# Dividing PSUM banks between two producers of an attention stage: three and three, or four and two

### What does this kernel compute?

```python
alibi = jnp.minimum(idx[None, :] - idx[:, None], 0).astype(jnp.float32)
bias = slopes[:, None, None] * alibi
scores = jnp.einsum('bhtd,bhsd->bhts', q, k) * scale + bias[None]
w = jax.nn.softmax(scores, axis=-1)
y = jnp.einsum('bhts,bhsd->bhtd', w, v)
```

### What was edited?

Of the eight PSUM banks, three held max products and three held scores; one collected the values and one served transposes and projections. Now four hold max products (banks 0 to 3) and two hold scores (banks 4 and 5); the values' bank moves from 3 to 6. The waits follow: a max product pair waits for the maxima up to the fourth before its second product instead of the third, and a score product for the second exponential before its own instead of the third. A fourth buffer takes the reduction's elementwise output (`masked`). No product, reduction or exponential is added or removed, and the order of steps is the same. The max products in the embedding stage use the four banks too.

```diff
-        masked = [tk(f"masked{i}", [P, T], BF16) for i in range(3)]
+        masked = [tk(f"masked{i}", [P, T], BF16) for i in range(4)]
...
-        psS = bank[0:3]
+        psS = bank[0:4]
...
-                pe.matmul(psS[(k + side) % 3][:, :], q_stack[deep, g, pair, t * P:(t + 1) * P],
+                pe.matmul(psS[(k + side) % 4][:, :], q_stack[deep, g, pair, t * P:(t + 1) * P],
                           k_stack[deep, g, pair, :], start=True, stop=True).then_inc(s_full.sem, 1)
...
-            dve.tensor_tensor_reduce(masked[k % 3][:, :], psS[k % 3][:, :], rel[:, first:first + T],
+            dve.tensor_tensor_reduce(masked[k % 4][:, :], psS[k % 4][:, :], rel[:, first:first + T],
...
-                                max_products(pe, 0, n, n, 3)
+                                max_products(pe, 0, n, n, 4)
...
-        psO, psP, psM = bank[3], bank[4:7], bank[7]
+        psO, psP, psM = bank[6], bank[4:6], bank[7]
...
-        def since(k):
-
-            return min(k + 1, 3)
+        def since(k, banks):
+
+            return min(k + 1, banks)
...
-                            max_products(pe, b, n, k, since(k + 1))
+                            max_products(pe, b, n, k, since(k + 1, 4))
...
-                            banks = [psP[(2 * k + i) % 3] for i in range(2)]
+                            banks = psP
...
-                                        pe.wait_ge(p_done.sem, p_done.at(b, 2 * n + side - since(2 * k + side)))
+                                        pe.wait_ge(p_done.sem, p_done.at(b, 2 * n + side - since(2 * k + side, 2)))
...
-                                act.activation(probs[n // GH % 2][:, hd, n % 2, :], psP[(2 * k + i) % 3][:, :],
+                                act.activation(probs[n // GH % 2][:, hd, n % 2, :], psP[i][:, :],
```

### What did one profiled run look like?

One profiled execution on the slowest core, in us unless ns is written; L12 is line 12 of the kernel. 1 busy time (PEld: TensorE's weight loads), 2 busy tenths in 40 slices (PEclk: granted clock), 3 DMA queues, 4 the chain that ended last, 5 costly groups with the idle time before them and its releaser, 6 DMA issues. The chain is left out here.

```text
span 716.5 us, 12917 instructions
## 1 busy us (share of the span) xinstructions
PE 580.3 (81%) x3869; PEld 394.2 (55%) x3869; DVE 408.9 (57%) x1042; ACT 316.7 (44%) x564; POOL 254.4 (36%) x214
## 2 busy tenths in 40 slices
PE   2899998488788887988888886319889889899892
PEld 2899996233234433443334423207778778778782
DVE  4645556667767666756676613204666666666632
ACT  2243442247656555654675363204434334334340
POOL 0354534200002050024202133523477384494533
PEclk9999999759989779985898589558999999999997
DMA  8766577501221113112310000420444445535122
GB/s 260 204 208 206 177 220 222 206 2 33 61 79 43 46 61 92 42 44 79 95 46 29 4 29 19 135 93 1 131 116 99 140 70 137 161 66 139 45 31 29
DMA packets 49137, 69.82 MB, mean 97 GB/s; under 512 B 7608, under 2 KB 32915, under 8 KB 49104
## 3 DMA queue, kind: packets, MB, share of 16 engines
q1 hardware_dynamic: 38064, 53.13, 24.6%
q0 software_dynamic: 6288, 7.77, 6.7%
q10 hardware_dynamic: 4752, 8.52, 3.3%
HBM read 46.10 MB, written 23.72 MB: 97 GB/s over the span
## 5 line engine op out<-in xcount | busy, mean ns | idle before, releaser
L289 DVE CUSTOM_DVE_ANT_0 masked<-bank,rel 128x512 bf16<-128x512 f32 x256 | 167.1, 688 | 77.1 <-PE bank L280 70.3
L970 ACT ACTIVATE probs<-bank 128x512 f32<-128x512 f32 x256 | 138.8, 594 | 104.2 <-PE bank L878 103.4
L1370 DVE TENSOR_TENSOR hidden<-act_raw,hidden 128x512 fp32r<-128x512 f32 x64 | 84.0, 1323 | 79.3 <-ACT hidden L1339 79.3
L280 PE MATMUL bank<-stacks 54*128 54x512 f32 x256 | 73.4, 570 | 38.0 <-DVE top_score L289 31.3
L1331 ACT ACTIVATE act_raw<-bank,b1T 128x512 f32<-128x512 f32 x64 | 43.8, 689 | 112.2 <-DVE hidden L1370 86.1
L1419 POOL DMA_INDIRECT out_dram<-given,taken x32 | 57.0, 1782 | 89.3 <-DVE given L1383 82.0
L280 PEld LDWEIGHTS bank<-stacks 54*128 54x128 f32 x256 | 27.2, 208 | 108.6 <-DVE top_score L289 78.7
L891 PE MATMUL bank<-probs,v_aug 128*32 128x512 f32 x512 | 81.1, 712 | 0.1
L878 PE MATMUL bank<-stacks 56*128 56x512 f32 x256 | 70.6, 543 | 0.0
L1152 POOL TENSOR_TENSOR m_rows<-m_raw,m_rows 4x512 fp32r<-4x512 f32 x16 | 20.2, 1264 | 140.4 <-ACT m_raw L961 140.4
L1180 POOL DMA_INDIRECT slots<-rows,slot_at x32 | 31.8, 994 | 59.7 <-DVE slot_at L1061 51.1
(11 more groups left out here) (164 smaller groups left out, 1240.6 us busy)
## 6 DMA issues: line engine op xcount, KB each, us to landing
stacks<-parts SPq DMA_DIRECT2D x192, 64.0 KB, 2.1
x_tiles_in<-in_x_dram SPq DMA_DIRECT2D x16, 512.0 KB, 4.9
parts<-qk_part ACTq DMA_DIRECT2D x32, 256.0 KB, 2.4
x_tiles_in<-in_L_ffn_W_dram SPq DMA_DIRECT2D x8, 1024.0 KB, 5.0
h_and_ln<-in_L_ffn_W_dram SPq DMA_DIRECT2D x8, 1024.0 KB, 7.5
slots<-empty SPq DMA_DIRECT2D x8, 520.0 KB, 6.0
taken<-slots SPq DMA_DIRECT2D x8, 520.0 KB, 3.7
out_dram<-h SPq DMA_DIRECT2D x8, 256.0 KB, 2.2
```

Of the source, the lines that this page charges most:

```text
L280: pe.matmul(psS[(k + side) % 3][:, :], q_stack[deep, g, pair, t * P:(t + 1) * P], k_stack[deep, g, pair, :], start=True, stop=True).then_i ...
L289: dve.tensor_tensor_reduce(masked[k % 3][:, :], psS[k % 3][:, :], rel[:, first:first + T], 1.0, LOWEST, ALU.add, ALU.max, top_score[g % 2] ...
L970: act.activation(probs[n // GH % 2][:, hd, n % 2, :], psP[(2 * k + i) % 3][:, :], ACT.Exp, scale=slope[g * GH + hd]).then_inc(p_done.sem, 1)
L1370: dve.tensor_tensor(hidden[1][:, k, :], act_raw[k % 2][:, :], hidden[0][:, k, :], ALU.subtract).then_inc(h_low.sem, 1)
```

### What were the times without the change?

| | before |
|---|---|
| median of three runs (lowest to highest) | 718.06 us (716.81 to 718.87) |
| the profiled execution's own time | 718.27 us |
| its span in the trace | 716.5 us |
| TensorE matmul (PE) busy | 580.3 us, 81% of the span |
| VectorE (DVE) busy | 408.9 us, 57% |
| ScalarE (ACT) busy | 316.7 us, 44% |
| mean granted clock of TensorE | 0.885 of full |
| stretch 270 to 345 us (attention): PE, DVE, ACT busy | 64.97, 48.01, 42.18 us; clock 0.82 |
| stretch 345 to 410 us (attention): PE, DVE, ACT busy | 56.50, 43.72, 37.42 us; clock 0.83 |

### What did the forecast say?

The prediction took TensorE, busiest and working in order, to bound the attention stage: 718 us less 25 us of maxima waits plus 44 us of exponential waits gave 737 us, between 717 and 756 us.

### Did it help?

Run time went up by 1.1%.

| | before | after |
|---|---|---|
| median (seven runs each) | 716.81 us (711.87 to 718.87) | 724.61 us (722.40 to 727.45) |
| ratio, 95% interval | | 1.0113 [1.0078, 1.0149] |
| span in the trace | 716.5 us | 722.2 us |
| first, last pair of key products (L878) starts at | 146.59, 434.29 us | 144.03, 440.06 us |

The change makes the kernel slower by 7.8 us, 1.1%. The stage from the first to the last key product is longer by 8.3 us (296.0 against 287.7 us); the work ahead of it ends 2.6 us earlier, and the experts behind it take what they took.

What follows compares the result with a forecast made beforehand.

Steps and rivals of the forecast that it cites:

- The removed term: Attention stage, max products (L280): they now need only maxima up to two pairs back, hiding 25 us of waits.
- The added term: Attention stage, two score banks: bias products wait for the preceding pair's exponentials; 64 steps at 0.65 us, plus 2 us.
- all of it lies on TensorE's in-order path: Attention stage: removed 25 us and added 44 us both count fully, since TensorE's in-order path ends the stage.
- The other side of the forecast: Side work and slower clock already part most steps: new waits 19 us, old 29 us gone, 708 us; chance faster 0.14.

### Why was the prediction wrong in size?

The forecast was slower by 19 us, from 25 us of waits removed and 44 us added, all of it on TensorE's in-order path. The direction was right; the measured cost was 7.8 us, 724.61 against 716.81 us.

**The main cause of the slowdown: with two score banks, a score pair waits for both exponentials of the pair just before it.** With that wait alone put into the kernel before, all banks in their old places and number, the kernel took 726.95 us, 1.0157 [1.0097, 1.0217] of before. A step (from one pair of key products to the next) without value products, at full clock and without side work, then took 1.69 us instead of 1.44 us, as in the changed kernel. That the banks lie elsewhere costs nothing that can be seen: with the banks in their new places and only the max wait put back the time was 727.15 us. The Trainium skill (PSUM — Partial Sum Buffer, "PSUM bank collisions raise a hardware error") says that where two engines meet in one quadrant of a bank the hardware does not arbitrate or stall but raises an error; semaphores keep the engines apart in every kernel here, so no run shows it.

**The removed term, 25 us: nearly right as a sum of waits.** The wait for the maxima fell by 21.4 us (31.3 to 9.9 us), and the max products' own busy time by 5.2 us (73.4 to 68.2 us). But little of it was gain in the regular step, since it lay in the same step as the new wait and beneath it: put back in the changed kernel, it made the time 727.15 instead of 724.61 us.

**The added term, 44 us: mis-sized, 34.5 us by the trace.** It took 64 steps at 0.65 us and 2 us more. The wait of a regular step at full clock was 0.46 + 0.26 = 0.72 us, where 0.85 us had been reckoned. The number of steps was off: 42 of the 64 steps without value products show the wait. In 19 of the other 22 transposes or projections already part two score pairs, and in three TensorE waits for a load or a maximum instead. In all the wait grew by 23.8 us (3.1 to 26.9 us), and the bias products took 10.7 us more of TensorE's time (43.1 to 53.8 us), since those of the two sides no longer overlap.

**The step that failed: "all of it lies on TensorE's in-order path".** The forecast took every longer step to be seen at the end. In the kernel before, TensorE waited in each image but the last for the load of the next image's second group of queries and keys, 6.6 us in three waits, and key products at half clock (0.77 to 0.79 us instead of 0.47) followed within two steps of each. A part of the longer steps only filled that wait: the step with the wait and the one behind it took 21.5 us before and 14.5 us after, summed over the three images. With that load issued three steps earlier, the old deal (three and three banks) took 702.78 us and the new one (four and two) 721.31 us, 18.5 us apart instead of 7.8 us. So the load, which the forecast put at nothing though the waits of the whole run listed it, had hidden more than half of that distance. Of the 11.0 us by which the two traces move apart in the attention stage, those six steps hold 7.9 us; the rest lies in other steps, where clock and load are not told apart. That 18.5 us is near the forecast's 19 us is therefore in part luck: with the earlier load the new deal's wait for the maxima is 25.3 us less, its wait for the exponentials 25.8 us more and its bias products 11.7 us longer, while the clock of the stage is lower too (0.86 against 0.88). What was reckoned well is two regular steps in a row, one with value products and one without: 0.85 us added less the 0.53 us wait removed makes 0.32 us, and the trace shows 0.30 us.

**The other side of the forecast**, 708 us if the new waits were small and the old ones went whole, needed short exponentials. With only a quarter of each exponential's columns the step fell to 1.05 us with the new deal against 1.44 us with the old, and the time was still the same, 710.99 and 712.43 us: the faster steps waited 7.4 us for rows of maxima to be loaded, a wait that the old deal did not have.

**The clock.** In the kernel before, behind the longest of these waits for the load (2.86 us), the mean granted clock from 275.73 to 279.68 us was 0.57 and a pair of key products took 0.79 us; with the earlier load the clock stayed at 1.00 over these steps and the pair took 0.47 us (of TensorE's levels, 2.4 GHz at 1.00 and 1.2 GHz where it is halved). The Trainium skill (TensorE: Matmul & The Clock Gate, "HAM oscillation — how this bites in real kernels") tells of a tile that starts cold behind a wait for a DMA; these rows agree, but for the pair of max products right behind the wait, which still ran at a granted clock of 1.00 and took 0.50 us.

### What carries over to other kernels?

When banks are taken from one pair of producer and consumer and given to another, compare what each wait adds to the same step, not the two waits' sums over the run: the removed wait (0.53 us) lay beneath the added one (0.72 us), and the step grew by 0.25 us. Then look for loads that the longer or shorter steps will meet: a wait for a load takes up a slowdown (18.5 us came down to 7.8) and eats a gain (with short exponentials 0.39 us won in a regular step, 1.4 us in the whole). A load that stands behind another in one queue is worth moving before banks are dealt anew: here that alone brought the kernel before from 714.4 to 702.8 us.

### What did the runs show of the hardware?

Two short waits between matmuls of one step (0.46 and 0.26 us) left the granted clock as it was; one wait of 2.86 us for a load was followed, after one pair at full clock, by 3.95 us at a mean granted clock of 0.57. So the wait cost more than itself: its own step took 3.78 us against 1.44 us with the earlier load, and the step behind it 3.93 us against 2.37 us.
